# Two graph-attention layers: in the first, where VectorE drains the accumulators, and over how many tiles TensorE goes bank by bank

### Which function is being tuned?

```python
# first layer, H = 16
seq = (x @ W_seq).reshape(N, H, DH)
score1 = einsum('nhd,d->hn', seq, a1); score2 = einsum('nhd,d->hn', seq, a2)
scores = leaky_relu(score1[:, :, None] + score2[:, None, :], 0.2)
scores = scores + (1.0 - adj)[None] * -65500.0
attn = softmax(scores, axis=-1)
hidden = einsum('hij,jhd->ihd', attn, seq).reshape(N, D)
x = layernorm(x + elu(hidden @ W_out + b_out))
# second layer, H = 8: the same kind of attention with elu, then four dense steps
x = layernorm(x + gnn1(x, adj))
```

### Which lines change?

`BLOCK` and `AHEAD` become fields of a layer. The second layer keeps 3 and 4. In the first, `block` is 2: TensorE goes bank by bank through the first two and the last two tiles of a head, and slots of tile 2 and tile 13 are freed as those of the middle. And `ahead` is 2: VectorE issues the four drains of the head before in front of the mask of tiles 2 and 3, and not of tiles 4 and 5.

```diff
--- before.py
+++ after.py
@@ -28,7 +28,6 @@
 PARTS = 3
 UNITS = 16
 FREED0 = 8
-AHEAD = 4
 PAIR = 2
 
 
@@ -55,7 +54,7 @@
 class Layer:
 
 
-    def __init__(self, name, heads, body_units, vector_tiles, whole_tiles, second_slots, early, masked):
+    def __init__(self, name, heads, body_units, vector_tiles, whole_tiles, second_slots, early, masked, block, ahead):
         self.name = name
         self.H = heads
         self.DH = D // heads
@@ -72,6 +71,8 @@
         self.vector_tiles = vector_tiles
         self.whole_tiles = whole_tiles
         self.EARLY, self.MASKED = early, masked
+        self.BLOCK, self.AHEAD = block, ahead
+        self.FREED = T - block
         self.scalar_tiles = [t for t in range(T) if t not in vector_tiles]
         self.split_tiles = [t for t in range(T) if t not in whole_tiles]
         self.SECOND, self.OWN_SECOND = second_slots
@@ -89,8 +90,8 @@
         return s % self.UH
 
 
-L0 = Layer("l0", 16, 4, (5, 13), (0, 1), (8, 4), 10, 12)
-L1 = Layer("l1", 8, 4, (), (), (8, 8), 4, 4)
+L0 = Layer("l0", 16, 4, (5, 13), (0, 1), (8, 4), 10, 12, 2, 2)
+L1 = Layer("l1", 8, 4, (), (), (8, 8), 4, 4, 3, 4)
 LAYERS = (L0, L1)
 
 
@@ -303,19 +304,16 @@
 
 
 
-        BLOCK = 3
-        FREED = T - BLOCK
-
         def slot_free(engine, gate, lay, q, s, t):
 
             n = lay.name
             if isinstance(q, int) and q == 0 and s == 0:
                 return
-            if t >= FREED:
+            if t >= lay.FREED:
                 engine.wait_ge(S[n, "acc_ready"], BANKS * lay.SB * q + BANKS * s)
             else:
                 engine.wait_ge(S[n, "mask_slots_free"],
-                               FREED * lay.SB * q + (FREED * (s - 1) + max(BLOCK, t + 1) + FREED0))
+                               lay.FREED * lay.SB * q + (lay.FREED * (s - 1) + max(lay.BLOCK, t + 1) + FREED0))
             engine.sem_inc(gate, 1)
 
         block = ctx.enter_context(nc.Block())
@@ -830,7 +828,7 @@
                     dve.wait_ge(S[n, f"row_loaded{s % 2}"], 16 * (SB // 2) * q + 16 * (s // 2 + 1))
                     share = s + UH
                     for t in range(lay.EARLY if first else 0, T, PAIR):
-                        if t == AHEAD and not first:
+                        if t == lay.AHEAD and not first:
                             for b in range(0, BANKS, 2):
                                 drain_banks(*before, b)
                         if not first or t >= lay.MASKED:
@@ -1125,18 +1123,18 @@
                         parts = 1 if first else SB * q + (lay.UH * (s // lay.UH) + FIRST_SHARES)
                         pe.wait_ge(S[n, "lo_made"], parts)
                         pe.sem_inc(pe_gate, 1)
-                        masks_wait(q, s, BLOCK - 1)
+                        masks_wait(q, s, lay.BLOCK - 1)
                         for b in range(BANKS):
                             if first and lay is L0 and b == 4:
                                 pe.wait_ge(S[n, "v_copied"], T)
 
                             pe.wait_ge(S[n, "acc_free"], SB * BANKS * q + (BANKS * s + b + 1))
                             pe.sem_inc(pe_gate, 1)
-                            for t in range(BLOCK):
+                            for t in range(lay.BLOCK):
                                 for it in range(b * lay.per_bank, (b + 1) * lay.per_bank):
                                     last = products(s, t, it)
-                        last.then_inc(S[n, "mask_slots_free"], BLOCK)
-                        for t in range(BLOCK, T - BLOCK):
+                        last.then_inc(S[n, "mask_slots_free"], lay.BLOCK)
+                        for t in range(lay.BLOCK, T - lay.BLOCK):
                             if first and t == FIRST_PARTS[1].start:
                                 pe.wait_ge(S[n, "lo_made"], 2)
                             masks_wait(q, s, t)
@@ -1147,7 +1145,7 @@
                             pe.wait_ge(S[n, "lo_made"], FIRST_SHARES)
                         masks_wait(q, s, T - 1)
                         for b in range(BANKS):
-                            for t in range(T - BLOCK, T):
+                            for t in range(T - lay.BLOCK, T):
                                 for it in range(b * lay.per_bank, (b + 1) * lay.per_bank):
                                     last = products(s, t, it)
                             last.then_inc(S[n, "acc_ready"], 1)
```

### What does the profiler show before the change?

The page is one execution under the profiler, slowest core; times in us unless marked ns, Lnnn a source line. Parts: engine busy times, 40 slices in busy tenths (PEclk is TensorE's granted clock), DMA queues, the critical chain, the costliest instruction groups (busy, mean ns, idle before and its releaser), DMA issues.

```text
span 1053.6 us, 31474 instructions
## 1 busy us (share of the span) xinstructions
PE 1010.7 (96%) x13096; PEld 865.3 (82%) x13096; DVE 863.7 (82%) x1258; ACT 819.2 (78%) x671; POOL 2.7 (0%) x8
## 2 busy tenths in 40 slices
PE   6999999999899999999999989999999999999996
PEld 2469999999899999996554469999999999998442
DVE  4688999999899999996886258888778888777676
ACT  1589999999999999991353289988888888892450
POOL 0000000000000000000000000000000000000000
PEclk9999999999999999999999999999999999999999
DMA  9951111111111111103412121000100001001322
GB/s 353 399 211 43 43 43 43 42 43 43 43 42 43 43 43 43 52 3 124 136 40 80 43 61 42 22 22 21 33 31 22 21 22 41 22 2 61 100 80 80
DMA packets 21277, 70.67 MB, mean 67 GB/s; under 512 B 2865, under 2 KB 3761, under 8 KB 16657
## 3 DMA queue, kind: packets, MB, share of 16 engines
q1 hardware_dynamic: 20432, 67.19, 17.8%
q10 hardware_dynamic: 704, 1.48, 0.4%
HBM read 60.07 MB, written 8.59 MB: 65 GB/s over the span
## 4 chain that ended last, share of the span: by engine, by line
PE 84%; DVE 7%; issue 4%; ACT 3%; DMA 1%; DVEq 1%; ACTq 0%
PE psum L1116 56%; PE psum L1077 9%; PE psum L1195 5%; PE psum L1107 4%; PE psum L1261 3%; PE psum L1238 2%; PE psum L1111 2%; DVE arena L759 2%; PE psum L1157 2%; ACT arena L470 2%; DVE num L787 2%; DMA w_proj<-w_seq 1%; PE psum L1057 1%; PE psum L1273 1%; PE psum L1267 1%
## 5 line engine op out<-in xcount | busy, mean ns | idle before, releaser
L470 ACT ACTIVATE arena<-arena,thr_unit 128x1024 uint8<-128x1024 f32 (+1 forms) x480 | 694.5, 1533 | 5.0 <-PE psum L1116 3.0
L1116 PE MATMUL psum<-arena 128*128 128x100 bf16 (+1 forms) x9472 | 691.8, 224 | 3.6 <-DVE arena L738 1.7
L1116 PEld LDWEIGHTS psum<-arena 128*128 128x128 fp8e4 x9472 | 640.6, 96 | 6.1 <-issue 5.9
L759 DVE SCALAR_TENSOR_TENSOR arena<-arena,near 128x1024 uint32<-128x1024 uint32 (+1 forms) x256 | 244.3, 954 | 50.5 <-ACT arena L470 50.5
L1116 PE MATMUL psum<-arena,w_proj 128*128 128x100 bf16 x1792 | 171.7, 206 | 0.0
L787 DVE TENSOR_REDUCE num<-psum 128x264 f32<-128x792 f32 (+1 forms) x128 | 120.2, 972 | 27.8 <-PE psum L1116 25.6
L1116 PEld LDWEIGHTS psum<-arena,w_proj 128*128 128x128 fp8e4 x1792 | 125.9, 95 | 0.0
L1077 PE MATMUL psum<-w_proj,feat 128*128 128x512 f32 x256 | 114.8, 604 | 8.3 <-DMA w_proj<-w_seq 8.3
L776 DVE TENSOR_SCALAR arena<-arena 128x512 uint32<-128x512 uint32 (+1 forms) x184 | 92.8, 504 | 14.3 <-PE psum L1116 9.2
L1077 PEld LDWEIGHTS psum<-w_proj,feat 128*128 128x128 f32 x256 | 48.7, 194 | 67.5 <-issue 59.2
L1107 PE MATMUL psum<-arena 128*128 128x200 bf16 x512 | 84.5, 252 | 17.0 <-DVE num L787 17.0
(11 more groups left out here) (78 smaller groups left out, 587.9 us busy)
## 6 DMA issues: line engine op xcount, KB each, us to landing
arena<-adjT SPq DMA_DIRECT2D x16, 1024.0 KB, 8.8
arena<-rows SPq DMA_DIRECT2D x15, 1024.0 KB, 4.8
arena<-rows SPq DMA_DIRECT2D x16, 512.0 KB, 3.8
arena<-x SPq DMA_DIRECT2D x16, 256.0 KB, 2.7
x_keep<-arena SPq DMA_DIRECT2D x16, 256.0 KB, 2.1
arena<-x_keep SPq DMA_DIRECT2D x16, 256.0 KB, 2.7
out<-arena SPq DMA_DIRECT2D x16, 256.0 KB, 2.1
feat<-xT SPq DMA_DIRECT2D x3, 1024.0 KB, 13.3
```

The costliest lines, as they stand in the source:

```text
L470: nc.scalar.activation(firsts(lay, t).bitcast(u8), row(lay, s % 2), ACT.Identity, bias=thr_unit[:, s % 2, 0, t:t + 1], scale=BIG)\
L759: nc.vector.scalar_tensor_tensor(out=tiles, in0=tiles, scalar=SIGNS, in1=near_pair(lay, s, t).bitcast(u32), op0=ALU.bitwise_xor, op1=ALU.b ...
L1116: last = nc.tensor.matmul(bank_out(lay, it, m, m + 1), tiles[m][:, at], src[:, m, :], start=(first and i == 0), stop=(t == T - 1), skip_gr ...
```

### How fast was the old version?

| what | value |
|---|---|
| time, median of 3 (lowest, highest) | 1055.63 us (1054.24, 1055.71) |
| the profiled execution: its time, its span | 1055.33 us, 1053.6 us |
| busy shares of the span: TensorE, VectorE, ScalarE | 96%, 82%, 78% |
| first layer's masks and products | from about 42 to 484 us |
| TensorE waiting for drains in it | 17.0 us in 12 waits |
| one drain of two banks, one mask of a pair, one comparison on VectorE, one shift | 0.98, 1.22, 1.28, 0.69 us |
| in one head: start of the second pair's mask, start of the first drain | 271.10 us, 274.04 us |
| products of tiles 3 to 15 of the first head: 420 recorded, without a gap | 18.87 us |

### What was expected?

The prediction took ScalarE's gapless comparisons, 26.5 us a head, to set the first layer's pace, with gains only at the stretch's two ends. Its terms, -1.4 - 2.7 - 1.9 + 1.1 = -4.9 us, gave 1050.9 us, range 1048.6 to 1054.8.

### Faster or slower?

New time over old: 1.0028, so close to no change.

| | before | after |
|---|---|---|
| median (11 executions each) | 1054.45 us (1054.19 to 1056.31) | 1057.19 us (1056.27 to 1059.41) |
| profiled execution: time, span | 1055.33, 1053.6 us | 1057.19, 1055.4 us |
| ratio after/before | | 1.0028, 95% interval 1.0020 to 1.0036 |
| TensorE, VectorE, ScalarE busy | 96%, 82%, 78% | 96%, 82%, 78% |
| first drain of the first head, of the last head | 91.45, 480.50 us | 91.49, 481.20 us |

The kernel became 2.7 us slower. The two profiled executions are 1.8 us apart, and the difference lies whole in front of the output projection: from its first addition on VectorE to the end both take 563.9 us (1053.6 - 489.73, 1055.4 - 491.53). The profiled execution of before is itself 0.9 us above its median; that part isn't explained by the traces.

A forecast was written before the change was run, and what follows sets the result against it.

The forecast's parts named there:

- TensorE's stall for the drains goes, and it follows ScalarE by 2.6 to 2.9 us more closely: First layer's end: drains ahead of the second mask pair let VectorE and TensorE follow ScalarE closer; terms -2.7 and -1.9 us.
- the second term: First layer's end: TensorE's stall for the last drains goes; about 1.7 us in the text, 1.9 in the sum.
- The front of ScalarE's stretch gives 1.4 us, carried through: First layer's front: an opening block of two tiles removes nearly all of ScalarE's 1.52 us wait, gaining 1.4 us throughout.
- Banks finished over two tiles give back 1.1 us: First layer's end: first pair of banks ready 2.2 us before the products end, not 3.2; costs 1.1 us.
- The way to the other side that I named: First layer's heads: VectorE idles at early drains, masks come late, 0.3 us in each of 15 heads; 1060 us, slower 0.08.
- the four terms: First layer: front -1.4, closer following -2.7, TensorE's last-drain stall -1.9, banks over two tiles +1.1 us.

### Why was the prediction wrong?

**The main cause of the outcome.** The change made the last head of the first layer longer, from 22.58 to 24.99 us between first drains, and made TensorE run at half rate behind it; the heads in front of it gained only 1.7 us together. Told along TensorE: its last product of the first layer ended just 0.4 us earlier, its first two banks were ready 1.1 us later against that end because the closing block has two tiles and not three, and the slow clock behind cost 1.1 us. That is -0.4 + 1.1 + 1.1 = +1.8 us between the profiled executions; the medians are 2.7 us apart. With the block of three put back in the last head alone the kernel took 1055.67 us and not 1057.19, and its profile had the distance of before from the first head's first drain to the projection's first addition (398.2 us; before 398.3, with the change 400.0).

**"TensorE's stall for the drains goes, and it follows ScalarE by 2.6 to 2.9 us more closely": the step that failed.** The sum gave 2.7 and 1.9 us for it, and with 1.4 from the front the last product was to end 6 us earlier; it ended 0.4 us earlier (483.25 and 483.63 us, from where TensorE's wait for the projection starts). (The text had put the second term at 1.7 and not 1.9, and 4.9 us below 1055.63 is 1050.7 and not 1050.9; neither matters here.) TensorE did stop waiting for drains (17.0 us before, 1.4 after) and waited as long in sum for VectorE's shifts (15.2 us). I had looked at each engine's place behind ScalarE, but not at the loop that the early drains close between VectorE and TensorE. From VectorE's shift of tiles 10 and 11 it goes over TensorE's products of tiles 10 to 13 and of two banks of the last two (6.6 us) to VectorE's first drain, and from there over 19.0 us of VectorE's work to the next such shift: 25.9 us with the hand-overs. VectorE alone needs 25.4. So it neither came nearer to ScalarE at the rate I assumed nor reached it by the last head: that head's opening drain came 1.7 us earlier than before (456.2 and 457.9 us), where the sum wanted 1.4 + 2.7. With that one shift issued in front of a comparison and nothing else altered, VectorE's wait at the middle heads' drains was gone, heads were 25.6 us apart and the kernel took 1054.39 us. So the loop is shown to set the heads' distance. The shift's place was worth just 0.3 us a head, since VectorE's own work then sets the distance, and in that order it takes 25.6 us.

The loop starts with a debt as well. In the second head VectorE used to make the masks of tiles 2 and 3, a comparison and a shift while TensorE finished the first head, and then waited 3.24 us. Now it must drain first, waits 7.24 us, and has those 2.9 us of work still ahead of it behind a drain that starts at the same time (91.45 and 91.49 us).

**"The front of ScalarE's stretch gives 1.4 us, carried through": happened, and was worth nothing here.** ScalarE ended at 472.4 us and not 473.8. But only what ScalarE gates can inherit this, and VectorE's waits for it were down from 9.8 to 2.7 us. With the short blocks kept and the drains back at the third pair, where ScalarE does gate, the opening drain of the last head was 1.5 us earlier, as the sum had it. Yet that kernel took 1056.48 us, 1.6 above the kernel before: the last head's banks were late there too, and TensorE's wait in front of that head grew from 1.69 to 1.95 us, behind which its clock fell (1.7 us of full clock).

**What became of the 1.7 us in the last head.** The opening drain came 1.7 us sooner, but TensorE used to start 1.1 us behind it and now starts 1.9 us behind, when its own products of the head before are done. Then it waits 0.42 us for the shift of tiles 2 and 3, which now stands behind the drains. Its work on the head thus took 25.15 us and not 24.58, which leaves 0.4 us.

**"Banks finished over two tiles give back 1.1 us": right in size.** With three tiles in the last head alone that head was 1.01 us shorter. What I had left out is what stands behind it. TensorE ends as before but its next work, which needs the drained and normalised banks, is ready later: it stood idle 1.88 us and not 0.98, and its granted clock was 0.70 and 0.87 over the next 8 us, where it had been 1.00: time at 1.2 GHz instead of 2.4. Eight products took 4.83 us instead of 3.70. Such a wait isn't always followed by a fall: with the shorter blocks alone it was as long there and the clock stayed full. The Trainium skill ("TensorE: Matmul & The Clock Gate", section "HAM oscillation — how this bites in real kernels") describes a loss of this kind, a fall to half rate behind waits that is paid again at each of them, there behind DMA waits longer than this one, and reckons it as half the time at the low clock. By the granted clock 1.7 us of full rate are missing here, of which 1.1 us reach the first addition. In the kernel with early drains and blocks of three tiles at both ends of each head, 1124.63 us long in its one execution, a fall came in each head, 2.3 us of full clock each time.

**The way to the other side that I named** had the time lost in the middle heads, 0.3 us in each, with ScalarE short of slots. VectorE did wait there, 0.4 us a head, and until 194 us heads were 0.5 us further apart than before (25.88 and 25.38 us). But ScalarE ran without a gap from 70.8 to 472.4 us, and from 325 us on heads were 0.6 us closer than its 26.51 us, so in sum they were 1.7 us faster. The loss was in the last head, where none of the four terms looked for one.

**What was read rightly.** ScalarE's 26.5 us to a head are real: comparisons of 1.99 us, 1.89 us apart. The Trainium skill ("ScalarE: Activation LUTs", section "What ACT_TABLE_LOAD costs") gives about 1990 ns for such an instruction at 2048 elements with a bias operand, and about 93 ns of overlap between neighbours; the traces agree, with a median of 1988 ns before and 2014 ns after the change, and 1894 ns between starts in both. The mistake was to take the engine with no gaps for the one that bounds. Until 216 us, where VectorE's first wait for it comes, it did not set the pace in the kernel before either: heads were 25.4 us apart there (25.95 between the first two drains), VectorE's own time.

**What stays open.** 0.9 us of the 2.7 between medians isn't seen in the two profiles. Nor does the clock's fall make the whole difference: the three executions of the changed kernel with the highest mean granted clock (0.999) took 1056.7 to 1057.1 us, still 2.3 us or more above the median of before, and there is no trace of them. And the 25.6 us of the last head with the shift moved is longer than the 24.99 of the changed kernel; its profile shows one idle time of 0.43 us on TensorE there with no releaser, and I did not follow the rest.

### What carries over to other kernels?

When an instruction is moved ahead in one engine's queue, follow the cycle from it over the other engine and back to its next instance, and add up the hand-overs: where this is longer than either engine's own work it sets the period, and the waits only change their place (17.0 us before, 17.0 us after). Then reckon the last round by itself, since it has other limits than the middle ones: here a block of two tiles was right in the middle (with a closing block of three in every head the kernel took 1061.6 us) and a block of three at the end, and the two losses took separate mends (1054.4 us with one, 1052.3 us with both).

### What did the runs show of the hardware?

TensorE's clock made small waits dear. Waits of 0.98 and 1.69 us in these traces were followed by full clock; those of 4.3 us in each head by falls to 0.5. Waits of about 1.9 us did both: in front of the projection two kernels had a granted clock of 0.70 in 4 us behind one of 1.88 us and a third had none; of four of 1.95 us in the kernel with short blocks alone two were followed by a fall. One of 2.07 us was followed by none, one of 2.42 us by a fall.

What a fall costs depends on what stands behind it. Each of them took 1.7 us of full clock in the kernels with short waits. In the kernel with short blocks alone the one in front of the last head made that head longer; the one at 352 us only shortened TensorE's next wait, to 0.34 us, where others there are of 1.95, and moved no drain. The kernel before has one too, behind a wait of 3.36 us, which the change removed (that wait is then 1.37 us), and there too the next drain came 25.38 us later, by VectorE's own time:

```profile
276.00:280.00 4.00, 4.00 (x43) 3.79 (x41) 4.00 (x6) 4.00 (x3) 0.00 (x0) 0.57 0.00 0
```

The changed kernel's own executions spread over 3.1 us (1056.3 to 1059.4): the three with a mean clock of 0.999 took 1056.7 to 1057.1 us, the other eight had a median of 1058.0 us. That fits falls that come in some executions and not in others, but one of the eight was the fastest of all.
